# Filling 64-row products up to 128 rows, and splitting the MLP's second layer into fp32r parts, in a windowed attention block

**Profile.** How to read it: one execution, slowest core, us unless ns; L and a number is a source line. 1 busy time by engine, 2 the same in 40 slices (tenths; PEclk the granted TensorE clock), 3 DMA queues, 4 the chain that set the end, 5 groups by cost and what they waited for, 6 DMA issues and landing times.

```text
span 336.6 us, 5235 instructions
## 1 busy us (share of the span) xinstructions
PE 294.4 (87%) x1980; PEld 201.8 (60%) x1980; DVE 165.6 (49%) x435; ACT 129.2 (38%) x245; POOL 84.4 (25%) x131
## 2 busy tenths in 40 slices
PE   0799979999889778878888878699898999999996
PEld 0433376557466556656566556448766657868696
DVE  4953384126567567646675677246489211111011
ACT  1144654223546456535553555453001444140400
POOL 3294631003001133303341433470046600000000
PEclk9999998999959999979997999858755699999999
DMA  6660042994005679765864585830000000101011
GB/s 185 172 159 0 2 81 50 177 179 83 1 2 100 121 127 167 126 127 99 173 139 103 105 170 147 214 90 13 14 0 1 0 2 0 47 2 47 0 49 47
DMA packets 19409, 27.94 MB, mean 83 GB/s; under 512 B 6052, under 2 KB 16196, under 8 KB 17560
## 3 DMA queue, kind: packets, MB, share of 16 engines
q1 hardware_dynamic: 16840, 24.95, 34.9%
q0 software_dynamic: 2016, 2.46, 3.8%
q10 hardware_dynamic: 528, 0.20, 0.4%
HBM read 5.81 MB, written 1.57 MB: 22 GB/s over the span
## 4 chain that ended last, share of the span: by engine, by line
PE 60%; DMA 21%; SPq 8%; DVE 6%; issue 2%; ACT 1%; ACTq 0%; DVEq 0%
DMA qop<-bias 16%; PE ps L1229 12%; PE ps L1244 9%; PE ps L933 7%; PE ps L988 6%; PE ps L968 5%; PE ps L1193 3%; PE ps L1022 3%; PE ps L1087 2%; PE ps L1061 2%; SPq L300 2%; DMA qop<-shift_rest 2%; SPq L301 2%; PE ps L917 2%; PE ps L1134 2%
## 5 line engine op out<-in xcount | busy, mean ns | idle before, releaser
L756 DVE TENSOR_REDUCE nmax<-ps 98x2 f32<-98x392 f32 x96 | 53.4, 566 | 41.3 <-PE ps L1022 39.9
L1022 PE MATMUL ps<-kop,qop 126*98 126x196 f32 x192 | 39.2, 291 | 10.8 <-DMA qop<-bias 8.3
L565 ACT ACTIVATE pm<-ps 98x784 f32<-98x784 f32 x48 | 39.4, 830 | 18.5 <-PE ps L1061 18.4
L1022 PEld LDWEIGHTS ps<-kop,qop 126*98 126x98 f32 x192 | 25.7, 176 | 22.3 <-DMA qop<-bias 12.3
L1244 PE MATMUL ps<-w2t,gl 128*128 128x192 f32 x192 | 32.0, 328 | 0.0
L1061 PE MATMUL ps<-qop,kop 128*98 128x196 f32 x192 | 29.0, 278 | 3.3 <-DMA qop<-shift 2.5
L1244 PEld LDWEIGHTS ps<-w2t,gl 128*128 128x128 f32 x192 | 31.1, 190 | 0.7 <-issue 0.7
L761 DVE TENSOR_REDUCE nmax<-ps 120x1 f32<-120x316 f32 x48 | 23.1, 485 | 15.9 <-PE ps L1028 14.6
L633 ACT ACTIVATE gl<-ps,b 128x512 f32<-128x512 f32 x24 | 16.4, 688 | 35.2 <-PE ps L1229 35.1
L437 POOL DMA_DIRECT2D den<-osb x11 | 7.1, 645 | 80.8 <-ACT osb L582 80.8
L1061 PEld LDWEIGHTS ps<-qop,kop 128*98 128x98 f32 x192 | 23.9, 186 | 5.2 <-DMA qop<-shift 2.6
(11 more groups left out here) (129 smaller groups left out, 457.9 us busy)
## 6 DMA issues: line engine op xcount, KB each, us to landing
qop<-bias SPq DMA_DIRECT2D x8, 448.0 KB
kop<-hl SPq DMA_DIRECT2D x12, 280.5 KB
qop<-hl SPq DMA_DIRECT2D x12, 256.0 KB
kop<-hl SPq DMA_DIRECT2D x12, 140.2 KB
bias<-in_x SPq DMA_DIRECT2D x4, 384.0 KB, 4.6
qop<-hl SPq DMA_DIRECT2D x12, 128.0 KB
xres<-in_x SPq DMA_DIRECT2D x2, 768.0 KB, 7.4
out<-xn SPq DMA_DIRECT2D x8, 192.0 KB, 2.0
```

The source lines that it names most:

```text
L565: a.activation(pm[0:HALF, gi], ps[0:HALF, b0:b0 + 2, 0:2 * WIN], ACT.Exp).then_inc(s["exp_done"], 1)
L756: v_.tensor_reduce(nmax[0:HALF, h % 2, 2 * n:2 * n + 2], ps[0:HALF, bank, 0:2 * WIN].rearrange("p (t k) -> p t k", t=2), AX.X, ALU.max, ne ...
L1022: o = mm(ps[0:HALF, bank, WIN * t:WIN * (t + 1)], q[0:R_MAX, WIN * n + HALF * t:WIN * n + HALF * (t + 1)], kk[0:R_MAX, WIN * n:WIN * (n + ...
```

**Old kernel.**

- three runs: 338.98 us median (336.39 to 343.41)
- the profiled execution: 338.49 us, of which the span shown by the trace is 336.6 us
- PE busy, PEld busy: 294.4 us (87%) in 1980 instructions, 201.8 us (60%)
- DVE, ACT, POOL busy: 165.6 us (49%), 129.2 us (38%), 84.4 us (25%)
- mean granted TensorE clock: 0.912 of full speed

**Computes.**

```
h   = layer_norm(x)                          # 192 channels, gain and bias
win = pad to 28 x 28, cut into windows of 14 x 14 (4 per image)
q, k, v = win @ qkv_w + qkv_b                # 192 -> 576, 12 heads of 16
attn = softmax(q*scale @ k.T + bias_h + bias_w)   # relative positions
x2  = x + (attn @ v) @ proj_w + proj_b       # 192 -> 192
h2  = layer_norm(x2)
out = x2 + gelu(h2 @ mlp_w1 + mlp_b1) @ mlp_w2 + mlp_b2   # 192 -> 768 -> 192
```

**Modification.** Products of 64 rows become products of 128 rows in five places. In four of them one operand or both are zero in rows 64 to 127: q and k (`ht1`, `wqp[1]`), v (`htw[1]`, `wq1`), the bias of the hidden layer (`w11`, which was loaded in both halves before too, with a vector that is zero there) and the projection of the last four heads (`on1`, `wp1`). In the fifth, the fifth product of the hidden layer (`w11l`), the second half holds low parts, so that low x low is added. `ht1`'s and `wq1`'s second halves are zeroed on GpSimd at the start, `wp1`'s and `on1`'s there before the second layer norm. `pm` moves up in SBUF to make room.

The second layer no longer multiplies `gl` and `w2t` in fp32. VectorE splits the weights once (`second_weights`) and each of the 24 pieces of `gl` (`hidden_parts`, a cast and a subtraction of 512 columns), and TensorE adds three fp32r products for each fp32 product of before.

```diff
-            ("w11", [P, MLP]), ("w11s", [P, MLP], F32R), ("w11l", [C - P, MLP], F32R), ("w2t", [P, 6, C]),
-            ("wp0", [P, C]), ("wp1", [C - P, C]), ("on0", [P, T]), ("rb", [P, 2, C]),
+            ("w11", [P, MLP]), ("w11s", [P, MLP], F32R), ("w11l", [P, MLP], F32R), ("w2t", [P, 6, C]),
+            ("wp0", [P, C]), ("wp1", [P, C]), ("on0", [P, T]), ("rb", [P, 2, C]),
...
+            for n, a_ in enumerate((ht1, wq1)):
+                g.memset(a_[C - P:P], 0.0).then_inc(s["ht_zero"], 1)
+                pool.wait_ge(s["ht_zero"], n + 1)
             pool.wait_ge(s["w_in"], 2 * 16)
...
             pool.wait_ge(s["late_in"], N_LATE)
+            g.memset(wp1[C - P:P], 0.0).then_inc(s["wp_zero"], 1)
+            pool.wait_ge(s["wp_zero"], 1)
...
             store_heads_output(HEADS - 2)
+            pool.wait_ge(s["xpb_ready"], NCH)
+            pool.wait_ge(s["pv_done"], 4 * HEADS - 2)
+            g.memset(on1[C - P:P], 0.0).then_inc(s["wp_zero"], 1)
+            pool.wait_ge(s["wp_zero"], 2)
...
+            def second_weights():
+                dve.wait_ge(s["hidden_in"], N_HIDDEN)
+                dve.wait_ge(s["st_done"], 6 * HEADS)
+                v_.tensor_copy(w2h[:], w2t[:]).then_inc(s["w2_high"], 1)
+                dve.wait_ge(s["w2_high"], 1)
+                v_.tensor_tensor(w2l[:], w2t[:], w2h[:], ALU.subtract).then_inc(s["w2_split"], 1)
+            def hidden_parts(c):
+                for m in range(6):
+                    n = 6 * c + m + 1
+                    dve.wait_ge(s["gl_ready"], n)
+                    if c >= 2 and m == 0:
+                        dve.wait_ge(s["m2_done"], 2 * (c - 1))
+                    v_.tensor_copy(glh[:, c % 2, m], gl[:, c % 2, m]).then_inc(s["glh_ready"], 1)
+                    dve.wait_ge(s["glh_ready"], n)
+                    v_.tensor_tensor(gll[:, c % 2, m], gl[:, c % 2, m], glh[:, c % 2, m],
+                                     ALU.subtract).then_inc(s["gll_ready"], 1)
...
             second_channels_lo(1)
+            second_weights()
+            hidden_parts(0)
             second_channels_lo(2)
+            hidden_parts(1)
             results(0)
             second_channels_lo(3)
-            for c in range(1, NCH):
-                results(c)
+            for c in range(2, NCH):
+                hidden_parts(c)
+                results(c - 1)
+            results(NCH - 1)
...
-                    for kc, (wt, r) in enumerate(((wq0, P), (wq1, C - P))):
-                        o = mm(ps[0:n, VALUE_BANKS[u % 4], C * k:C * (k + 1)], htw[kc][0:r, c0:c0 + n], wt[:, 2 * C:3 * C],
+                    for kc, wt in enumerate((wq0, wq1)):
+                        o = mm(ps[0:n, VALUE_BANKS[u % 4], C * k:C * (k + 1)], htw[kc][:, c0:c0 + n], wt[:, 2 * C:3 * C],
                                start=(kc == 0), stop=(kc == 1))
...
-                             (w11s, h2s[:, c % 2]), (w11l, h2s[0:C - P, c % 2]))
+                             (w11s, h2s[:, c % 2]), (w11l, h2s[:, c % 2]))
...
             def second_layer(c):
-                pe.wait_ge(s["gl_ready"], 6 * (c + 1))
+                pe.wait_ge(s["gll_ready"], 6 * (c + 1))
...
-                            o = mm(ps[:, 4 + u % 2, C * k:C * (k + 1)], gl[:, c % 2, m, P * t:P * (t + 1)], w2t[:, m],
-                                   start=(m == 0), stop=(m == 5))
+                            high, low = (a[:, c % 2, m, P * t:P * (t + 1)] for a in (glh, gll))
+                            for i, (g_, w) in enumerate(((high, w2h[:, m]), (high, w2l[:, m]),
+                                                         (low, w2h[:, m]))):
+                                o = mm(ps[:, 4 + u % 2, C * k:C * (k + 1)], g_, w, start=(m == 0 and i == 0),
+                                       stop=(m == 5 and i == 2))
```

More of the change, by code:

```diff
@@ L131, in window_attention_block @@
         _, (ht0, ht1, xf0, xf2, xf1, wq0, wq1, relc, reld8, wpe0, wpe1, vb, reld4) = room(
-            split, ("ht0", [P, T]), ("ht1", [C - P, T]), ("xf0", [P, T]), ("xf2", [P, T]),
-            ("xf1", [P, T]), ("wq0", [P, 3 * C]), ("wq1", [C - P, 3 * C]), ("relc", [P, 2, 2 * WS - 1]),
+            split, ("ht0", [P, T]), ("ht1", [P, T]), ("xf0", [P, T]), ("xf2", [P, T]),
+            ("xf1", [P, T]), ("wq0", [P, 3 * C]), ("wq1", [P, 3 * C]), ("relc", [P, 2, 2 * WS - 1]),
             ("reld8", [P, 2, 2 * WS - 1, A8]), ("wpe0", [P, C]), ("wpe1", [C - P, C]), ("vb", [P, 2, P]),
@@ L139, in window_attention_block @@
         xt = bias8[:, 0].rearrange("p l t -> p (l t)")[:, 0:NT * C].rearrange("p (t c) -> p t c", t=NT)
-        wqp = [bias8[:, 0].rearrange("p l t -> p (l t)")[0:r, NT * C + 3 * P * k:NT * C + 3 * P * (k + 1)]
-               for k, r in enumerate((P, C - P))]
+        wqp = [bias8[:, 0].rearrange("p l t -> p (l t)")[:, NT * C + 3 * P * k:NT * C + 3 * P * (k + 1)]
+               for k in range(2)]
         htw = (bias4[:, 0], bias4[:, 1])
-        _, (qop2, kop2, ppad, osb, prest, ot0, pm) = room(
+        pm_at, (qop2, kop2, ppad, osb, prest, ot0) = room(
             split, ("qop2", [ROWS, T], F32R), ("kop2", [ROWS, KCOLS], F32R), ("ppad", [P, 2, B * REST]),
-            ("osb", [P, 2, QUAD]), ("prest", [PAIR, B * REST]), ("ot0", [P, T]), ("pm", [P, 4, 2, 2 * WIN]))
-        _, (on1,) = room(split, ("on1", [C - P, T]))
+            ("osb", [P, 2, QUAD]), ("prest", [PAIR, B * REST]), ("ot0", [P, T]))
+        _, (pm,) = room(pm_at, ("pm", [P, 4, 2, 2 * WIN]))
+        _, (on1,) = room(pm_at, ("on1", [P, T]))
+        kops_at = end - 4 * (-(-KCOLS // 8) * 8) * 2
+        qops_at = kops_at - 2 * 4 * T
+        _, (glh,) = room(qops_at, ("glh", [P, 2, 6, CHUNK], F32R))
+        _, (gll,) = room(gl_at, ("gll", [P, 2, 6, CHUNK], F32R))
+        _, (w2h, w2l) = room(end - 2 * 4 * 6 * C, ("w2h", [P, 6, C], F32R), ("w2l", [P, 6, C], F32R))
         rd = nc.alloc_sbuf_tensor_at("rd", [2 * A8, 2, T], F32R, offset=gl_at)
@@ L264, in _ @@
             load_x(1)
-            for wt, r0, r1 in ((wq0, 0, P), (wq1, P, C)):
+            for wt, r0, r1 in ((wq0, 0, P), (wq1[0:C - P], P, C)):
                 sp.dma_start(wt[:], qkv_w[r0:r1]).then_inc(s["w_in"], 16)
@@ L346, in _ @@
                                          den_parts[:, k, l]).then_inc(s["rd0_in"], 16)
-                    for dst, src in ((wp1[:], proj_w[P:C]), (w10[:], mlp_w1[0:P]), (w11[0:C - P], mlp_w1[P:C]),
+                    for dst, src in ((wp1[0:C - P], proj_w[P:C]), (w10[:], mlp_w1[0:P]), (w11[0:C - P], mlp_w1[P:C]),
                                      (w11[C - P:P], mlp_w1[P:C]), (w2t[:], mlp_w2.rearrange("(m p) c -> p m c", p=P))):
@@ L695, in window_order @@
                 dve.wait_ge(s["ht1_ready"], c + 1)
-                for kc, (ht, r) in enumerate(((ht0, P), (ht1, C - P))):
-                    v_.tensor_copy(htw[kc][0:r, 2 * c * WIN:2 * (c + 1) * WIN].rearrange("p (i h w) -> p i h w", i=2, h=WS),
+                dve.wait_ge(s["ht_zero"], 1)
+                for kc, ht in enumerate((ht0, ht1)):
+                    v_.tensor_copy(htw[kc][:, 2 * c * WIN:2 * (c + 1) * WIN].rearrange("p (i h w) -> p i h w", i=2, h=WS),
                                    natural(ht, 2 * c, 2)[:, :, 0:WS, 0:WS]).then_inc(s["htw_ready"], 1)
                 if c == NCH - 1:
-                    for kc, (ht, r) in enumerate(((ht0, P), (ht1, C - P))):
-                        for o, i in rest_views(htw[kc][0:r], ht):
+                    for kc, ht in enumerate((ht0, ht1)):
+                        for o, i in rest_views(htw[kc], ht):
                             v_.tensor_copy(o, i).then_inc(s["htw_ready"], 1)
@@ L925, in project @@
                 pe.wait_ge(s["wqp_ready"], 8)
+                pe.wait_ge(s["ht_zero"], 2)
                 pe.wait_ge(s["ht0_ready"], c + 1)
@@ L1123, in shift_of_hidden @@
                     mm(ps[:, 2, m:m + 1], w10[:, P * m:P * (m + 1)], vec[:, B2A:B2A + 1], start=True, stop=False)
-                    o = mm(ps[:, 2, m:m + 1], w11[0:C - P, P * m:P * (m + 1)], vec[0:C - P, B2B:B2B + 1], start=False, stop=True)
+                    o = mm(ps[:, 2, m:m + 1], w11[:, P * m:P * (m + 1)], vec[:, B2B:B2B + 1], start=False, stop=True)
                 o.then_inc(s["b1_done"], 1)
```

8 lines of the change are left out of this document (5 added, 3 removed).

**Estimate beforehand.** The prediction took TensorE to bound front and MLP, a loop from scores to operand loads the heads, and VectorE the second layer norm. Six terms summed to -16.8 us from 338.49, giving 321.7 us, range 312 to 332.

**Outcome.** Run time went down by 3.9%.

The changed kernel took 324.88 us in the median of four runs (322.6 to 326.0), the kernel before 340.34 beside it (336.39 to 343.41): a ratio of 0.961, 95% interval 0.950 to 0.973. (A run more than 1.5% above the fastest of the same kernel is left out of the ratios and intervals; the medians are of all runs.) The profiled execution took 322.6 us, its span is 320.8 (336.6 before).

A forecast was written before the change was run, and what follows sets the result against it.

The forecast's parts named there:

- 1, q and k: Front, q and k: 48 instructions at 0.44 us each take 21.1 us instead of 25.17, -4.1 us.
- 2, v ahead of scores: Front: v's 32 products save 2.4 us, but first scores wait 1.2 for head 0's bias load; -1.2 us.
- 3, v between scores, to the loop's first load: Front, between score pieces: six units of v take 1.36 us each instead of 1.81, -2.8 us.
- heads' loop: Loop over heads: moves forward with the front, as scores release each load; no gain of its own in the sum.
- 4, to second_layer(0): Tail's start to the first second layer: it starts near 279.0 us instead of 282.86, -3.9 us.
- 5, last two hidden chunks: Hidden layer, last two chunks: 60 products at 0.236 us take 14.2 us instead of 17.96, -3.8 us.
- 6, second layer: Second layer: 288 fp32r products at 0.107 us take 30.8 us instead of 31.8 for 192 fp32 instructions, -1.0 us.
- the first rival: 64-row stages: padding does nothing, the extra distance comes from starting a new PSUM sum; 337.5 us, chance 0.05.
- The half clock behind the new wait: TensorE at 56 us, or a longer idle at 240: half clock for longer, +3 to +6 us, chance 0.06.
- upstream 0.5: Before the second layer norm: faster projection of the last four heads wins about 0.5 us, as VectorE then sets the pace.
- The rival in which VectorE becomes the bound: Tail: VectorE's split at 3.4 us a piece sets the pace, 363.5 us; chance 0.04.
- the rival with dearer loads: Second layer: fp32r products with 128-column weight loads cost 0.134 to 0.157 us each, +7.8 to +14.4 us; chance 0.13.

The follow-up runs named there:

- the three sets: The changed kernel against the kernel before, in the first measurement and two repeats with nothing edited: ratios 0.961, 0.960 and 0.960.
- the reordered kernel: The kernel before with no rows filled, only its products in q and k, v and hidden layer reordered so 64-row ones stand together: 330.1 us, ratio 0.970.

**Why the prediction was right.**

It was right in its mechanism for the filled rows, and the time came out in the range. That the sum meets the profiled execution to 1.0 us is luck in part: 2.7 of the measured 15.8 us are the heads' loop's, for which the forecast had nothing, and which belong to that execution. Without them 13.1 us stand against 16.8. The ratios of the three sets (0.961, 0.960, 0.960) are a gain of 13 to 14 us, so the forecast gain was about 3 us too large.

| term | forecast | measured |
|---|---|---|
| 1, q and k | -4.1 | -4.0 |
| 2, v ahead of scores | -1.2 | with term 1 -3.95 to the first score; so 0.0 |
| 3, v between scores, to the loop's first load | -2.8 | -2.6 |
| heads' loop | 0 | -2.7 in this execution |
| 4, to second_layer(0) | -3.9 | -3.1 |
| 5, last two hidden chunks | -3.8 | -3.7 |
| 6, second layer | -1.0 | +0.3 |
| sum | -16.8 | -15.8 |

**Terms 1, 3 and 5** went by the rate of a uniform stream, and that is what showed: 0.442 us a product of q and k (forecast 0.44), 1.30 a unit of v (1.36), 7.0 us for 30 hidden products (7.1). The forecast took the distances beside the 64-row products as the price of mixing, and the reordered kernel shows it. In term 3 it missed a gain: the score piece behind each unit had stood behind a 64-row product too, and takes 0.19 us instead of 0.35, so a unit and its piece save 0.68 us at full clock where 0.45 were forecast. The Trainium skill, page "TensorE: Matmul & The Clock Gate", section "The mechanism", has weight loads overlap only where row groups differ. This case's trace disagrees: where the rows agree, products start 0.23 us apart, of which the 512 moving columns are 0.213, so the loads are hidden, and where the count changes it is 0.32 to 0.43. It spoke for the first rival, which fell.

**Term 2** found the right wait with too small a size: 2.15 us instead of 1.2, because head 0's bias load took 5.29 us where 4.5 were taken. The products saved 2.4 us, the wait took 2.15 of it, and the relative bias starts 0.5 us later behind the end of q and k than before. The half clock behind the new wait, a rival of its own at 3 to 6 us, came in three of eight executions, and in the first cost 1.5 us (0.35 in one unit of v, 1.17 in the next). How much of that reaches the end isn't shown: from the first score piece to the loop's first load the three took 39.3 to 39.8 us, and the five at full clock 37.5 to 40.0.

**Term 4** came out 0.8 short. Its step "upstream 0.5" gave nothing: the first gelu starts 27.65 us behind the load of the last denominators (27.58 before). The projection of the last four heads takes 2.9 us for 8 instructions of 128 rows at half clock, as it did at 64 rows, because there all products had the same row count already. I had priced row counts where only changes cost. Behind the first gelu the stage took about what was forecast. Whether TensorE (277.4 to 279) or VectorE (278.7) would be last was left open; it was TensorE, with 8.79 us for 30 products at a clock of 0.81, and VectorE's split ended 1.5 us ahead of it, each piece taking 1.07 to 1.16 us (forecast 1.2). The rival in which VectorE becomes the bound needed 1.66; its price came from a row beside a working GpSimd, which is idle in this stretch.

**Term 6** has the wrong sign through one figure: 0.1115 us a product instead of 0.107, still far from the 0.134 of the rival with dearer loads. The distance of 120 columns of weights, scaled by 128/120, gave 0.104, and the margin of 0.003 that I added was less than half of what was missing. And the old 31.8 us held some of the price of mixed rows: with filled rows the fp32 second layer takes 31.2, as its first product no longer stands behind a 64-row one (15.61 instead of 15.81 for the last 96). So the split itself costs 0.9, of which the filled rows give back 0.6. The Trainium skill, page "TensorE: Matmul & The Clock Gate", section "LDWEIGHTS (loading the stationary operand)", gives the weight load as columns over 1.2, 0.107 us for 128; the trace nearly agrees (0.111), and the runs at 96 and 144 columns show that the moving columns don't set the distance.

**Heads' loop and clock.** The 2.7 us of the loop belong to the execution: between its first load and that of the last denominators the fourteen profiled executions took 129.7 to 136.0 us, with the changed kernel at both ends and the kernel before at 132.4. This fits its median in all three sets (324.9, 327.4, 326.1), which lies above the profiled 322.6. What sets it is open: that stretch is a chain of loads and scores, which I didn't test by itself. The clock at the restart of hidden(0) varies too: 30 products took 7.5 us in two executions of the changed kernel (granted clock 1.00), 8.8 in the first (0.81), 10.0 with filled rows alone (0.70 in the mean).

**What to carry to other kernels.**

Read distances between starts, product by product, before deciding what a short contraction costs: a product of 64 rows beside its like was as fast as one of 128, and only a change between them cost (0.33 to 0.38 us in and out together). Put products of the same row count next to each other, which gave three quarters of the gain for no memory and no zeros, or fill the rows. And once a stage gets shorter, look at what the next one waits for: filling the new wait with work that was to be done anyway (-4 us), and moving another engine's long operation from beside the bound engine's short one (-5 us) moved the ratio from 0.960 to 0.929, nearly as far again as the change itself.

**What the runs showed of the hardware.**

- **A change of row count** between neighbouring products costs about the same in fp32 and fp32r: one short product between long ones adds (9.07 - 6.99) / 6 = 0.35 us in the hidden layer (0.38 with the 0.20 by which the second layer behind it is longer), and (25.17 - 21.21) / 12 = 0.33 us for the 12 units of q and k.
- **TensorE's clock fell while the engine never stood.** Products of 96 moving columns behind loads of 128 columns of weights went on at 0.111 us and then at half clock (0.50 granted), in each of the three stretches of one execution; with half of the columns left out the kernel took 23 us more. With 144 and 192 columns it stayed at 1.00 in the same stretches.
- **GpSimd holds VectorE up even in tiny operations**: 128x4 elements in 1.52 to 1.63 us instead of 0.17 beside an addition of 128x768 elements. The Trainium skill, page "GPSIMD Engine Reference", section "Specifications", has the two share their SBUF interfaces, with contention for VectorE's instructions in a 2-port mode or with two SBUF inputs. The trace agrees that they contend, and shows that the short operation, which has one SBUF input, ends only when the long one ends; in which mode it ran no trace shows.
